# Node stage: logits in two column halves, mean from a sum, variance on ScalarE, two of three normalisations on VectorE, and an earlier start of the first stage

### What does this kernel compute?

```python
def gnn(h):                                  # h = layernorm(x)
    ft = einsum('nhd,ed->nhe', h, W_fc)
    e = leaky_relu((ft*attn_l).sum(-1)[src] + (ft*attn_r).sum(-1)[dst], 0.2)
    alpha = segment_softmax(e, dst)
    agg = segment_sum(alpha[:, :, None] * ft[src], dst)
    return relu(einsum('nhd,ed->nhe', h, W_res) + agg)

def ffn(x):                                  # soft mixture of 64 experts, x = layernorm(x1)
    xn = rms_norm(x) * norm_weight
    tok = l2_normalize(xn)
    sl = l2_normalize(slots) * scale[:, None]
    logits = tok @ sl.T                      # 10000 x 64
    y = softmax(logits, over nodes).T @ xn   # 64 x 768
    y = expert_mlp(y)                        # fc1 768->96, gelu, fc2 96->768, a pair of weights for each slot
    return softmax(logits, over slots) @ y

x1 = x + gnn(layernorm(x))
out = x1 + ffn(layernorm(x1))
```

### What was edited?

In the node stage:

- The logits of a tile are no longer six products with uT as the weights. slT is the weights (64 columns wide), uT is moved, and the two halves of the feature chunks go to the two halves of the output partitions of bank 2. ScalarE copies that to slg, and one product with `pair` (two identities stacked) adds the halves and turns them round, into bank 5.
- The sum of x1 comes with the instruction that writes x1, and a small multiply makes the mean; ScalarE computes the sum of squares about the mean from x1. bn_stats and bn_aggr are gone.
- VectorE writes hn for two of three tiles, ScalarE for the third.

At the beginning the weights that the first stage needs have a semaphore of their own, TensorE transposes the edge lists first, the slots' norms, scaling and transposes move behind the first stage, and so do two memsets. At the end of the edge stage five small loads become two. The buffers are laid out anew to fit, and the counts of semaphores follow.

```diff
@@ -387,6 +388,21 @@
             return weights[:, :, :].rearrange("p t (j h i) -> p (t j) h i", j=G, h=2)[:, :, part, :]
+        def on_scalar(st):
+            return st.slot % NG == 0
+        def normalised(eng, st):
+            if on_scalar(st):
+                eng.wait_ge(n_hh, st.div(3) + 1)
+            else:
+                eng.wait_ge(n_hd, st.lap * 4 + st.slot - st.slot // NG)
...
                              lst[E_FULL * P:].rearrange("(a p) -> a p", a=1)).then_inc(s_edge_in, 16)
-            sp.dma_start(wfc2[:, 0:DH], w_fc[:, :]).then_inc(s_in, 16)
-            sp.dma_start(wfc2[:, DH:2 * DH], w_fc[:, :]).then_inc(s_in, 16)
-            sp.dma_start(attn_sb[:, :], attn[:, :]).then_inc(s_in, 16)
+            sp.dma_start(wfc2[:, 0:DH], w_fc[:, :]).then_inc(s_w, 16)
+            sp.dma_start(wfc2[:, DH:2 * DH], w_fc[:, :]).then_inc(s_w, 16)
+            sp.dma_start(attn_sb[:, :], attn[:, :]).then_inc(s_w, 16)
             for half in range(2):
                 rows = slice(half * DH, (half + 1) * DH)
-                sp.dma_start(wfcT[rows, :], w_cat[DH:2 * DH, :]).then_inc(s_in, 16)
+                sp.dma_start(wfcT[rows, :], w_cat[DH:2 * DH, :]).then_inc(s_w, 16)
             sp.wait_ge(s_edge_pad, 3)
             for half in range(2):
                 rows = slice(half * DH, (half + 1) * DH)
@@ -455,8 +471,7 @@
                         .then_inc(b_in, 16)
                 sp.wait_ge(e_z, t + 1)
                 sp.dma_start(seg_rows[t * P:(t + 1) * P, :], zo[:, t % 4, :]).then_inc(e_out[t % 4], 16)
-                if t >= ahead:
-                    sp.dma_start(rr[t:t + 1, :], zo[P - 1:P, t % 4, :]).then_inc(b_in, 16)
+            sp.dma_start(rr[ahead:ET, :], zo[P - 1:P, :, :]).then_inc(b_in, 16)
             def load_w(load):
@@ -552,12 +567,6 @@
             g.affine_select(out=tri[:, :], in_=tri[:, :], compare_op=ALU.is_gt, fill=0.0, base=0,
                             pattern=[[1, ET]], channel_multiplier=-1).then_inc(s_pool, 1)
-            g.wait_ge(s_sq, 1)
-            g.tensor_scalar(s_norm[:, 1:2], s_norm[:, 0:1], EPS * EPS, None, ALU.max).then_inc(s_pool, 1)
-            g.wait_ge(s_pool, POOL_SET + 1)
-            g.tensor_tensor(s_norm[:, 2:3], s_norm[:, 1:2], kc[0:S, 0:1], ALU.pow).then_inc(s_pool, 1)
             def dst_table(k):
                 if k >= 4:
...
                 g.sem_inc(go, 1)
-                g.tensor_scalar(pw[:, 0, at], mvn[:, par, at, 1], 1.0 + EPS, EPS * EPS, ALU.mult, ALU.add).then_inc(n_pw, 1)
+                g.tensor_scalar(pw[:, 0, at], mvn[:, par, at, 1], (1.0 + EPS) / D, EPS * EPS, ALU.mult, ALU.add).then_inc(n_pw, 1)
                 g.wait_ge(n_pw, base + 1)
@@ -708,9 +717,6 @@
             mm, tr = nc.tensor.matmul, nc.tensor.transpose
-            pe.wait_ge(s_in, IN_DMAS)
-            mm(bank(6, 2 * H), wfc2[:, :], attn_sb[:, :], start=True, stop=True).then_inc(s_pe, 1)
             pe.wait_ge(s_ident, 2)
             pe.wait_ge(s_dve, 4)
             for i, m in enumerate((e_srcf, e_dstf, e_flag)):
@@ -721,14 +727,11 @@
             mm(ps[0:ET, 7 * 512 + 256:7 * 512 + 256 + ET], sel_last[:, :], dst_f[:, :], start=True, stop=True)
             mm(ps[0:ET, 7 * 512 + 256 + ET:7 * 512 + 256 + 2 * ET], ident[:, 0:1].broadcast_to([P, ET]), dst_f[:, :],
                start=True, stop=True).then_inc(s_pe, 1)
-            pe.wait_ge(s_copies, 11)
-            pe.wait_ge(s_dve, 16)
-            for c in range(C):
-                last = tr(bank(7, S, c * S), slots_sq[:, c * P:(c + 1) * P], ident[0:S, 0:S])
-            last.then_inc(s_pe, 1)
-            pe.wait_ge(s_dve, 23)
+            pe.wait_ge(s_w, W_DMAS)
+            mm(bank(6, 2 * H), wfc2[:, :], attn_sb[:, :], start=True, stop=True).then_inc(s_pe, 1)
+            pe.wait_ge(s_dve, 22)
...
+            pe.wait_ge(s_in, IN_DMAS)
+            pe.wait_ge(s_slot, 5)
+            for c in range(C):
+                last = tr(bank(6, S, c * S), slots_sb[:, c * P:(c + 1) * P], ident[0:S, 0:S])
+            last.then_inc(s_slot, 1)
...
             def x_transposes(st):
-                pe.wait_ge(n_hh, st.t + 1)
+                normalised(pe, st)
                 for c in range(C):
                     last = tr(bank(0, P, c * P), hn[:, st.ring(3), c * P:(c + 1) * P], ident[:, :])
                 last.then_inc(n_t1, 1)
-            def slot_logits(st, par):
+            def half_logits(st):
+                pe.wait_ge(n_ev3, st.t + 1)
+                if st.after(1):
+                    pe.wait_ge(n_sl, st.t)
+                for i in range(C // 2):
+                    for half in range(2):
+                        c = half * (C // 2) + i
+                        last = mm(ps[half * S:(half + 1) * S, HALVES * 512:HALVES * 512 + P], slT[:, c, :],
+                                  uT[:, c * P:(c + 1) * P], start=(i == 0), stop=(i == C // 2 - 1))
+                last.then_inc(n_lg, 1)
+            def slot_logits(st):
                 k = st.slot % NG
-                pe.wait_ge(n_ev3, st.t + 1)
-                if k == 0 and st.after(6):
-                    pe.wait_ge(n_L, st.div(3) - 1)
-                for c in range(C):
-                    last = mm(bank(LOGITS[par], S, k * S), uT[:, c * P:(c + 1) * P], slT[:, c, :], start=(c == 0), stop=(c == C - 1))
-                last.then_inc(n_lg, 1)
+                pe.wait_ge(n_sl, st.t + 1)
+                if k == 0 and st.after(3):
+                    pe.wait_ge(n_L, st.div(3))
+                mm(bank(LOGITS, S, k * S), slg[:, :], pair[:, :], start=True, stop=True).then_inc(n_ls, 1)
             def group_transpose(q, par, tiles, rows, first):
                 pe.wait_ge(n_L, q + 1)
@@ -912,13 +930,14 @@
                         pe.wait_ge(n_ev3, st.t - 1)
                     x_transposes(st.shift(1))
                 if st.after(2):
-                    back = st.shift(-2)
-                    slot_logits(back, back.slot // NG % 2)
+                    half_logits(st.shift(-2))
                 if k == 0 and st.after(6):
...
                     group_inputs(st.div(3) - 2, NG, P, st.slot)
                 if st.after(1):
                     pe.wait_ge(n_ev1, st.t + (1 if tail else 2))
                     u_transposes(st.shift(-1))
+                if st.after(2):
+                    slot_logits(st.shift(-2))
                 if not tail:
                     x_products(st.shift(1))
                 if k == 1 and st.after(4):
@@ -1024,10 +1045,6 @@
         def _(act):
             def copy(o, i):
                 return nc.scalar.activation(o, i, ACT.Copy)
-            act.wait_ge(s_in, IN_DMAS)
-            nc.scalar.activation(slots_sq[:, :], slots_sb[:, :], ACT.Square, accum_out=s_norm[:, 0:1]).then_inc(s_sq, 1)
             def table_out(t0, k, rows):
                 act.dma_start(node_table[bass.ds(t0 * P, (k - 1) * P + rows), :]
@@ -1137,6 +1154,10 @@
                 act.wait_ge(e_mm, t + 1)
                 copy(zo[:, j, 0:D], bank(2 * b, D)).then_inc(e_z, 1)
+            act.wait_ge(s_in, IN_DMAS)
+            nc.scalar.activation(rs[0:S, 0:D], slots_sb[:, :], ACT.Square, accum_out=s_norm[:, 0:1]).then_inc(s_slot, 1)
+            act.wait_ge(s_slot, 2)
+            nc.scalar.activation(s_norm[:, 2:3], s_norm[:, 1:2], ACT.Sqrt).then_inc(s_slot, 1)
             act.wait_ge(e_ft, 1)
             copy(flagT[:, :, 0:P], ps[0:EG * H, 0:GROUPS * P].rearrange("p (n e) -> p n e", e=P)).then_inc(e_flag_ev, 1)
@@ -1193,32 +1214,53 @@
                 nc.scalar.activation(usq[:, :], uu[:, st.slot, :], ACT.Square,
                                      accum_out=usum[:, par, st.slot % NG:st.slot % NG + 1]).then_inc(n_sq, 1)
+            def variance(st, par):
+                k = st.slot % NG
+                act.wait_ge(n_mv, st.t + 1)
+                if st.after(1):
+                    act.wait_ge(n_var, st.t)
+                nc.scalar.activation(xsq[:, :], x1[:, st.ring(3), :], ACT.Square, bias=mvn[:, par, k, 0:1], scale=-1.0,
+                                     accum_out=mvn[:, par, k, 1:2]).then_inc(n_var, 1)
             def ev3(st):
                 act.wait_ge(n_t3, st.t + 1)
                 if st.after(1):
                     act.wait_ge(n_lg, st.t)
                 copy(uT[:, :], bank(0, D)).then_inc(n_ev3, 1)
+            def halves(st):
+                act.wait_ge(n_lg, st.t + 1)
+                if st.after(1):
+                    act.wait_ge(n_ls, st.t)
+                copy(slg[:, :], bank(HALVES, P)).then_inc(n_sl, 1)
             def node_step(st):
                 if not (isinstance(st.t, int) and st.t == FULL):
                     ev1(st.shift(1))
-                    hh(st.shift(2))
+                if st.after(2):
+                    halves(st.shift(-2))
+                if not (isinstance(st.t, int) and st.t == FULL):
+                    if on_scalar(st.shift(2)):
+                        hh(st.shift(2))
                 if st.slot % NG == 2 and st.after(5):
```

(114 more changed lines are left out.)

### Where does the old version spend its time?

One profiled execution on the slowest core, in us unless ns is written; L12 is line 12 of the kernel. 1 busy time (PEld: TensorE's weight loads), 2 busy tenths in 40 slices (PEclk: granted clock), 3 DMA queues, 4 the chain that ended last, 5 costly groups with the idle time before them and its releaser, 6 DMA issues.

```text
span 1100.8 us, 24871 instructions
## 1 busy us (share of the span) xinstructions
PE 921.0 (84%) x7741; PEld 739.3 (67%) x7741; DVE 831.6 (76%) x1695; ACT 567.3 (52%) x1124; POOL 426.9 (39%) x594
## 2 busy tenths in 40 slices
PE   1999999677999993669999999999999667597777
PEld 0999999554556552668888888888888455354444
DVE  5888888366788872759999999999999585475545
ACT  1778888533455551346676667666676223022111
POOL 1155552388865401525554455544554240000000
PEclk9999999879999995879999999999999878899888
DMA  4899999778999945956665565555554499999999
GB/s 137 283 363 365 363 367 357 250 293 310 372 392 366 363 191 202 334 212 213 201 201 196 185 205 193 175 197 186 183 190 150 146 364 401 400 358 414 415 414 379
DMA packets 121776, 310.59 MB, mean 282 GB/s; under 512 B 25920, under 2 KB 27356, under 8 KB 121722
## 3 DMA queue, kind: packets, MB, share of 16 engines
q1 hardware_dynamic: 76762, 205.36, 50.1%
q0 software_dynamic: 15488, 51.24, 14.5%
q10 hardware_dynamic: 29472, 53.29, 13.6%
HBM read 197.55 MB, written 127.09 MB: 295 GB/s over the span
## 4 chain that ended last, share of the span: by engine, by line
DVE 28%; PE 11%; issue 10%; DMA 6%; ACTq 2%; DVEq 1%; ACT 1%; POOL 1%; POOLq 0%; SPq 0%
DVE gat L1551 7%; DVE x L1554 7%; PE ps L1006 4%; DMA out<-xo 3%; DVE bnn L1556 3%; PE ps L989 3%; DVE uu L1568 2%; DVE bnn L1557 2%; PE ps L974 2%; ACTq L1247 2%; DMA xo<-x_dram 2%; DVE mvn L1562 1%; DVE gmax L1518 1%; DMA xn<-x 1%; DVE pg L1534 1%
## 5 line engine op out<-in xcount | busy, mean ns | idle before, releaser
L897 PE MATMUL ps<-wres,hnT 128*128 128x128 f32 x948 | 122.5, 280 | 12.2 <-DVE gat L1551 11.3
L571 POOL DMA_INDIRECT tga<-node_table,dst_i x80 | 87.8, 1097 | 114.5 <-DMA node_table<-table 72.9
L591 POOL DMA_INDIRECT xg<-node_rows,src_i x80 | 105.5, 1318 | 57.5 <-DVE vv L1423 30.0
L897 PEld LDWEIGHTS ps<-wres,hnT 128*128 128x128 f32 x948 | 115.5, 197 | 12.8 <-issue 11.7
L740 PE MATMUL ps<-wfc,haT 128*128 128x132 f32 x948 | 121.5, 278 | 0.4 <-ACT table L1026 0.4
L1661 DVE TENSOR_TENSOR xo<-ps,xo 128x768 f32<-128x768 f32 x79 | 75.5, 957 | 57.8 <-PE ps L1006 50.7
L860 PE MATMUL ps<-slT,uT 128*128 128x64 f32 x948 | 116.0, 273 | 0.9 <-ACT uT L1026 0.9
L611 POOL DMA_INDIRECT agg<-seg_rows,ixn x80 | 87.4, 1093 | 71.6 <-POOL ixn L605 62.1
L740 PEld LDWEIGHTS ps<-wfc,haT 128*128 128x128 f32 x948 | 113.8, 192 | 0.9 <-issue 0.6
L860 PEld LDWEIGHTS ps<-slT,uT 128*128 128x128 f32 x948 | 113.3, 194 | 1.2 <-ACT uT L1026 1.1
L810 PE MATMUL ps<-vv,same 128*128 128x512 f32 x160 | 91.5, 654 | 13.6 <-DVE vv L1423 13.3
(11 more groups left out here) (254 smaller groups left out, 1976.4 us busy)
## 6 DMA issues: line engine op xcount, KB each, us to landing
wr<-w SPq DMA_DIRECT2D x32, 1152.0 KB, 12.4
seg_rows<-zo SPq DMA_DIRECT2D x80, 396.0 KB, 5.6
node_rows<-frow SPq DMA_DIRECT2D x78, 396.0 KB
xn<-x SPq DMA_DIRECT2D x79, 384.0 KB, 3.4
xa<-x ACTq DMA_DIRECT2D x78, 384.0 KB, 4.8
x_dram<-x SPq DMA_DIRECT2D x78, 384.0 KB, 2.5
out<-xo SPq DMA_DIRECT2D x78, 384.0 KB, 11.6
xo<-x_dram ACTq DMA_DIRECT2D x54, 384.0 KB, 13.2
```

What stands on the lines that cost most here:

```text
L571: g.indirect_dma_start(out=tga[:, k, :], out_offset=None, in_=node_table[:, :], in_offset=bass.IndirectOffsetOnAxis(ap=dst_i[:, k:k + 1], ...
L591: g.indirect_dma_start(out=xg[:, t % XR, :], out_offset=None, in_=node_rows[:, :], in_offset=bass.IndirectOffsetOnAxis(ap=src_i[:, t:t + 1 ...
L897: last = mm(bank(3, P, c * P), hnT[:, c * P:(c + 1) * P], wres[:, :], start=True, stop=True)
```

### What were the times without the change?

| what | value |
|---|---|
| time, median of three | 1104.02 us |
| profiled execution | 1102.62 us, span 1100.8 us |
| TensorE, VectorE, ScalarE, GpSimd busy over the span | 921.0, 831.6, 567.3, 426.9 us |
| the same in 600 to 840 us (node stage) | 232.75, 223.37, 166.84, 121.79 us; granted clock 1.00, DMA share 0.58 |
| the same in 60 to 300 us | 211.25, 180.55, 153.58, 141.94 us; granted clock 0.95, DMA share 0.94 |
| the same in 880 to 1100 us | 158.54, 126.16, 43.82, 12.41 us; granted clock 0.86, DMA share 1.00 |
| tiles in 600 to 800 us | 39 (instructions on uu and x1) |
| VectorE in the node stage, mean of one | gat 1.008, x1 0.958, bn_stats 0.695 and 0.409, aggregate 0.209, uu 1.015 us |
| ScalarE in the node stage, mean of one | hnT 0.810, hn 1.018, uT 0.805, square 0.836 with 0.194 to read the sum |
| first bn_stats of the first stage | starts at 22.99 us |

### What happened to the run time?

Slower: a run takes 0.57% more time than it did.

The changed kernel takes 1104.28 us, the median of 20 runs (1100.81 to 1114.89). The kernel before takes 1099.70 us, also over 20 runs (1094.19 to 1105.85). The ratio is 1.0057, with a 95% interval of 1.0039 to 1.0075: the kernel is slower by 4.6 us. The profiled execution took 1103.78 us, its span is 1102.0 us.

A forecast was written before the change was run, and what follows sets the result against it. It took TensorE and VectorE as nearly full in the node stage, with ScalarE's copies holding TensorE back. 1104 less 15 (node stage), 9.5 (beginning) and 1 (merged loads) gave 1078.5 us; predicted 1078 us, range 1061 to 1092.

The forecast's parts named there:

- The logits cost 0.96 us instead of 1.45 us on TensorE: Node stage, TensorE: products on halves about 0.72 us, two passes adding them 0.24; saves 0.48 us a tile.
- VectorE gives up about 0.5 us a tile: Node stage: statistics and aggregation go; two of three normalisations, a small multiply and a sum come; saves about 0.5 us.
- Three tiles of 5.65, 4.65 and 4.6 us: Node stage: durations laid end to end; ScalarE's variance and halves' copy precede its uT copy, and TensorE waits for PSUM bank 0.
- The mean of these, 4.95 us: Node stage: average tile of a group of three, so only 0.2 of TensorE's 0.48 us is kept.
- The node stage gains 15 us: Node stage: the 0.2 us kept a tile, over 79 tiles, makes 15 us.
- Nothing for the stages behind the node stage: Stages after the node stage: the forecast sum had no term for them.
- The beginning gains 9.5 us, the merged loads up to 1 us: Start: VectorE's 6.68 us wait for wn and about 2.4 us slot work go, 9.5 us; merged small loads 1 us at most.
- Slower only if the variance and the halves lengthen every tile by 0.4 us, to 1126 us: Node stage rival: variance and halves ahead of the uT copy add 0.4 us a tile, 1126 us; slower given 0.03.

### Why was the prediction wrong?

The forecast was 1078 us, a gain of 25.5 us; the kernel lost 4.6 us. In the traces most of the difference lies in the node stage: 15 us less were forecast for it, and it took 5.6 us more (418.9 us for 413.3 from the first to the last tile). Another 4.3 us came behind it, where nothing was forecast. Against both stands a node stage that starts 8.7 us earlier, which leaves 1.2 us between the two traced executions; over twenty runs each it is 4.6 us.

**The main cause: hn on VectorE, placed behind uu.** hn is the normalised tile that TensorE transposes next. In the changed kernel VectorE writes hn(t+2) behind gat, x1, the group's running sum, the mean and uu of tile t. In the one tile in three in which ScalarE also computes the group's exponentials, hn is done 4.45 us after gat began, and TensorE's transposes of hn wait for it until 711.78 us in the trace, although ScalarE's copy of uT had been done since 711.03. That tile grew from 4.36 to 5.15 us, and the node stage from 5.16 to 5.26 us a tile. With hn alone moved ahead of the running sum, the mean and uu, the kernel took 1091.79 us, 12.5 us less than the changed kernel (1104.28 us), the tile fell to 4.49 us, and the waits for hn were gone.

Point by point:

- *The logits cost 0.96 us instead of 1.45 us on TensorE.* Right in the main. The products on the halves took 0.88 us where 0.72 was put, those that add the halves 0.33 where 0.24 was put; in the chain of what waited for what the latter add only 0.17 us, since they overlap other products. Where TensorE sets the pace, in the tile with the product with pg, 6.23 us became 5.82 us. With the old logits put back in the changed kernel that tile was 6.23 us again, but the other two together took 9.75 us against 9.95: they did not need TensorE's time. The weight loads show where the time went: 12 loads of 64 columns take 0.64 us at line 870, 12 of 128 columns 1.42 us at line 915, both at a granted clock of 1.00. The Trainium skill ("TensorE: Matmul & The Clock Gate", LDWEIGHTS) says that a load's time goes by its columns; its formula gives an estimate of 53 and 107 ns each, and the trace, with 53 and 118 ns, agrees for the narrow ones and is a tenth above for the wide ones.
- *VectorE gives up about 0.5 us a tile.* Right: 223.37 us in 240 us at 5.16 us a tile is 4.80 us a tile, 194.27 us at 5.26 us is 4.26 us. VectorE's share was no guide to the time, since what counted was when one of its results came. The Trainium skill ("Perfetto Trace Analysis", Optimization Strategy) advises finding the gaps on the engine in question, which semaphore blocks it and which instruction updates that. The 8.1 us before TensorE's transposes with hn as releaser are such a gap. I did not lay VectorE's order out that way.
- *Three tiles of 5.65, 4.65 and 4.6 us, because ScalarE's work stands between its copies of hnT and uT.* This step failed. The first two came out at 5.82 and 4.80 us, the third at 5.15. I laid TensorE's and ScalarE's durations end to end and took VectorE's hn as always there in time. ScalarE's chain was real: with VectorE's hn out of the way the third tile was 4.49 us, and then cutting ScalarE's variance to 8 of 768 columns (the rest of the sum left out) took the kernel from 1091.79 to 1077.82 us. While hn stood behind uu, the same cut brought 3.6 us, and the transposes' wait for hn in 200 us grew from 8.1 to 13.2 us. So there were two chains of nearly the same length, one on each engine, and I had seen one.
- *The mean of these, 4.95 us.* Low even without the wait for hn: the three numbers give 4.97, and with hn moved the loop took 5.05 us a tile, 0.11 less than before, where about 0.2 was forecast. ScalarE's variance was put at 0.836 us and took 0.924.
- *The node stage gains 15 us.* It lost 5.6 us by the traces. From tile 18 to tile 72 it lost 0.102 us a tile; the first 18 lost nothing.
- *Nothing for the stages behind the node stage.* The prediction had no term for them, and no reason for that. From the last tile of the node stage to the last stage it took 111.9 us, before 107.6. With the old logits put back it was 107.5 us again, so the 4.3 us go with the new logits; the cause is open.
- *The beginning gains 9.5 us, the merged loads up to 1 us.* Too much at the first statistics, for which it was forecast (the wait of 6.68 us and the slot work of 2.4 us also make 9.1 and not 9.5): they moved up by 6.6 us. In the changed kernel's trace the node stage starts 8.7 us earlier, but that is luck as far as is known. The statistics moved up by 5.6 us in a kernel with only the new beginning, whose node stage starts just 2.9 us earlier and which gains 3.9 us as a whole (ratio 0.9958, 0.9934 to 0.9983). The wait for wn did go. What I left out is that the loads of xa, which stood behind the same wait, now start at 0.82 us, beside the small loads that the new chain needs. wfcT took 7.5 us to land instead of 2.0; VectorE's first cast started at 6.90 us (before, behind three memsets that have moved, at 6.08), where the edge lists had landed by 3.62 us before, and TensorE waited another 2.24 us for wfcT. Why the stages up to the first gat add to this lead in one kernel, and lose half of it in the other, is open; no run took that stretch apart.
- *Slower only if the variance and the halves lengthen every tile by 0.4 us, to 1126 us.* It was slower in another way: one tile in three lengthened by 0.79 us, by VectorE.
- The base was high: the three runs that I started from had a median of 1104.02 us, twenty have 1099.70 us. From that base the forecast gains lead to 1074 us, so this error made the miss look 4 us smaller than it is.

Going back does not help either. With all normalisations on ScalarE, beside the new variance, the kernel took 1110.31 us (four runs, 1107.72 to 1117.79) and the tile with the exponentials 5.51 us. VectorE was the right place for hn, at the wrong point of its program.

### What carries over to other kernels?

When work moves from one engine to another, lay out every engine that hands something to the loop, in program order, and ask at what time of the period each result is there; the sum of an engine's work does not tell it. An instruction whose inputs are ready long before (hn(t+2) needs only the loaded x and two numbers a row) should stand ahead of those that wait for this tile, above all where another engine waits for it. And a cut that brings little, as cutting ScalarE's variance short did with 3.6 us, may be hidden by a second chain: it brought 14.0 us once that was out of the way.

### What was not expected of the hardware?

- Two loads of 16 KB took 7.5 us to landing instead of 2.0, when six of 384 KB and one of 624 KB, issued on another queue, ran beside them. I had counted the small loads' time as unchanged. That the large ones are the cause is read from the trace; no run took them apart.
- In the edge stage an indirect gather of node rows takes GpSimd 1.652 us in the changed kernel and 1.318 us before, though the change does not touch the gathers. With the beginning alone it takes 1.625 us. The cause was not tried.

The two groups on the pages (columns as in the groups above), before:

```profile
L591 POOL DMA_INDIRECT xg<-node_rows,src_i x80 | 105.5, 1318 | 57.5 <-DVE vv L1423 30.0
```

and after:

```profile
L600 POOL DMA_INDIRECT xg<-node_rows,src_i x80 | 132.2, 1652 | 35.4 <-issue 24.1
```
